# An LSTM and feed-forward kernel of two layers: the early half of layer 0's input product, x in transposed layout, and the last chunk's second network taken step by step

## The chip, the cores and the metric

The kernel runs on one core of a Trainium2 chip. The metric is the device time of one execution in microseconds, lower is better. The core has five engines that work at the same time and wait for each other by semaphores: TensorE (PE in the profile; its weight loads are PEld), VectorE (DVE), ScalarE (ACT), GpSimd (POOL) and SyncE (SP), which here only issues DMAs. Each engine takes its own instructions strictly in the order in which they are written.

## The reference, cut to what matters

x is 16 sequences of 128 steps with 128 features. Each of two layers is an LSTM over the sequence and then a feed-forward network, and each layer's result is added to its input:

```python
x = x + _L0_ffn_ref(_L0_cond_ref(x, cond_1024, ...), ...)
x = x + _L1_ffn_ref(_L1_cond_ref(x, cond_1024, ...), ...)
# the LSTM of a layer (_cond_ref)
xW = jnp.einsum('ntd,dg->tng', x, Wx) + b
def step(carry, xw_t):
    prev_h, prev_c = carry
    i, f, o, g = jnp.split(xw_t + prev_h @ Wh, 4, axis=1)
    next_c = sigmoid(f) * prev_c + sigmoid(i) * tanh(g)
    next_h = sigmoid(o) * tanh(next_c)
# the second layer's network (_L1_ffn_ref): M = 64, INNER = 16
s = jnp.einsum('btd,dm->btm', x, Win) + bin_
h = jax.nn.relu(s[..., None] * W1 + b1)
g = jnp.einsum('btmh,mh->btm', h, W2) + b2
out = jnp.einsum('btm,md->btd', g, Wout) + bout
```

The first layer's network routes each token: it scores 8 clusters (the sign of the sum of 8 signatures each) and 64 tiles, picks one tile by table interpolation and largest value, gathers that tile's small spline network and its direction from a table, adds the result to the token and normalizes it.

## The kernel before, in words

Everything stays in SBUF. The 128 steps are cut into 16 chunks of 8 steps, so a chunk is 8 x 16 = 128 tokens. The four gates of a chunk live in one PSUM tile `pre` (128 x 4 x 8 x 16), two for each layer. First the bias is written there by ScalarE (`set_bias`, L683), then the product of x with the input weights is added (`x_part`, L463, one float32 matmul of 128 columns for each gate, which the profile records as two), and then each step adds its own product with the state (`h_part`, L487: 12 small matmuls with the upper half of h, which waits for VectorE, and 8 with the lower half, which waits for GpSimd).

One step of the recurrence is a loop through four engines: TensorE's 20 matmuls, `gate_tanh` (L688, ScalarE), `lstm_mix` (L926) and `lstm_cell` (L933, VectorE), `cell_tanh_` (L692, ScalarE), `lstm_h` (L939) and `lstm_h_now` (L944, VectorE), and `low_part` (L392, GpSimd), which takes the upper half off h.

The order of the work is written out by hand. There are 20 rounds of 16 halves. Even halves hold a step of layer 0 for chunk r, odd halves a step of layer 1 for chunk r-2 (one step late, `LAG1`). Round 0 and round 1 have steps of layer 0 only, rounds 16 to 18 of layer 1 only. Between the parts of a step each engine's `fill` puts the other work of earlier chunks at places given by tables, such as

```python
L0_X_AT = [9, 10, 11, 12]
L1_X_AT = [14, 15, 17, 18]
TURN_H_AT = [3, 4]
FFN1_END_AT, TURN_X_AT, FFN1_IN_AT = 4, 3, [6, 7]
```

The numbers are halves; 17 is half 1 of the next round. So the four parts of x for layer 0's next chunk stand in halves 9 to 12, those of layer 1 in halves 14, 15, 1 and 2. x comes token by token (`x_tok`) and is turned by TensorE in half 3 (L584), copied out by ScalarE (L724). Layer 1's network of chunk c: products L514 in halves 6 and 7, `s` by ScalarE (L741), 8 relus (L700) on ScalarE and 8 sums (L1027, L1030) on VectorE spread over halves 9 to 19, the closing product L572 and L573 in half 4, the addition L1079 and the store. For the last chunk all this comes after the last step. While rounds 0 and 1 run, VectorE also prepares the weights (`set_up`, 16 pieces in the odd halves), ScalarE and GpSimd those of layer 1 (L664 to L677, L402, L404).

## Time and profile before

| what | value |
|---|---|
| time, median of 3 runs | 339.74 us (339.6 to 339.84) |
| the profiled execution | 339.49 us, of which the span of the instructions is 337.7 us |
| TensorE clock granted | 1.000 of full speed throughout |
| PE busy | 288.2 us (85%), 5739 matmuls |
| DVE busy | 261.6 us (77%) |
| ACT busy | 207.3 us (61%) |
| POOL busy | 87.9 us (26%) |
| chain that ended last, by engine | PE 68%, DVE 16%, ACT 8%, issue 3% |

The span is the time from the first to the last instruction; 1.8 us of the execution lie around it. A start time in a row is counted from the start of the span. "Idle before" in square brackets is how long the engine had stood still before that row and what released it. The chain that ended last follows the work back from the last instruction, so its shares say which engine was waited for, not which was busiest.

### The profile page before, as it was taken

What the parts mean: (1) busy time and instruction counts of PE and PEld (TensorE: products, weight loads), DVE (VectorE), ACT (ScalarE), POOL (GpSimd) and SP (SyncE); (2) the same over time, 40 slices, a digit from 0 to 9 for tenths busy, and PEclk for the clock granted to TensorE, in tenths of its full rate; (3) what the DMA queues carried; (4) which work ended last, traced back from release to release, by engine and by line L of the source; (5) the groups of instructions that cost most, each with busy time, mean ns of one, the idle gap of its engine ahead of it and who ended that gap; (6) DMA issues with size and microseconds to landing.
All of it is one profiled execution on the core that took longest, in us unless ns stands there. A gap on an engine that the chain in (4) does not pass through costs nothing.

```text
span 337.7 us, 14758 instructions
## 1 busy us (share of the span) xinstructions
PE 288.2 (85%) x5739; PEld 259.8 (77%) x5739; DVE 261.6 (77%) x1677; ACT 207.3 (61%) x858; POOL 87.9 (26%) x352
## 2 busy tenths in 40 slices
PE   4454789999999999999999999999999998857441
PEld 4343678889898989898989898989989897745330
DVE  3478668788888889898988888888888888866353
ACT  3333345577767677677777676767677766654434
POOL 2031223232322323232323232323323322221110
DMA  3310000000000000000000000000000000000000
GB/s 89 92 18 12 2 11 2 10 5 10 3 20 2 18 5 18 2 15 8 2 21 2 19 3 17 6 17 3 19 3 20 12 3 10 2 12 2 8 2 17
DMA packets 8259, 4.58 MB, mean 14 GB/s; under 512 B 2977, under 2 KB 7676, under 8 KB 8188
## 3 DMA queue, kind: packets, MB, share of 16 engines
q1 hardware_dynamic: 8028, 3.36, 3.8%
q8 instruction: 45, 0.74, 0.9%
q10 hardware_dynamic: 160, 0.27, 0.3%
q14 instruction: 26, 0.21, 0.2%
HBM read 2.57 MB, written 1.05 MB: 11 GB/s over the span
## 4 chain that ended last, share of the span: by engine, by line
PE 68%; DVE 16%; ACT 8%; issue 3%; SPq 2%; DMA 1%; ACTq 0%; DVEq 0%
PE pre L487 37%; PE pre L463 20%; PE ps_d L572 4%; DVE mixed L926 4%; ACT gates L688 4%; ACT cell_tanh L692 3%; DVE h_high L939 3%; DVE gates L933 2%; DVE inner L1030 2%; PE ps_b L624 2%; PE ps_a L502 2%; PE ps_c L520 1%; PE ps_d L514 1%; DMA gamma<-in_L_ffn_norm_gamma 1%; ACT relus L700 1%
## 5 line engine op out<-in xcount | busy, mean ns | idle before, releaser
L487 PEld LDWEIGHTS pre<-h_high,whb 128*128 128x128 bf16 x3048 | 122.9, 108 | 50.2 <-DVE h_high L939 43.2
L487 PE MATMUL pre<-h_high,whb 128*128 128x16 f16 x3048 | 128.5, 177 | 27.2 <-DVE h_high L939 26.7
L392 POOL TENSOR_TENSOR h_low<-h_now,h_high 128x16 f16<-128x16 f32 x256 | 59.3, 232 | 235.7 <-DVE h_now L944 235.7
L463 PE MATMUL pre<-x_t,wx 128*128 128x128 f32 x256 | 96.4, 487 | 0.9 <-ACT wx L658 0.6
L487 PE MATMUL pre<-h_low,whb 128*128 128x16 f16 x2032 | 95.2, 176 | 0.0
L692 ACT ACTIVATE cell_tanh<-gates 128x16 f32<-128x16 f32 x256 | 55.3, 216 | 62.6 <-DVE gates L933 51.6
L688 ACT ACTIVATE gates<-pre 128x64 f32<-128x64 f32 x256 | 57.2, 223 | 51.0 <-PE pre L487 43.4
L487 PEld LDWEIGHTS pre<-h_low,whb 128*128 128x128 bf16 x2032 | 76.0, 105 | 0.5
L926 DVE SCALAR_TENSOR_TENSOR mixed<-gates 128x48 f32<-128x48 f32 x256 | 53.9, 210 | 26.7 <-ACT gates L688 23.4
L939 DVE TENSOR_TENSOR h_high<-mixed,cell_tanh 128x16 f16<-128x16 f32 x256 | 44.9, 175 | 29.2 <-ACT cell_tanh L692 20.1
L463 PEld LDWEIGHTS pre<-x_t,wx 128*128 128x128 f32 x256 | 63.8, 313 | 1.3 <-ACT wx L658 0.7
L700 ACT ACTIVATE relus<-s,kb,kw 128x128 f32<-128x128 f32 x128 | 61.1, 483 | 0.0
L933 DVE SCALAR_TENSOR_TENSOR gates<-mixed 128x16 f32<-128x16 f32 x256 | 46.7, 182 | 5.7
L944 DVE TENSOR_TENSOR h_now<-mixed,cell_tanh 128x16 f32<-128x16 f32 x256 | 43.2, 169 | 0.0
L1030 DVE SCALAR_TENSOR_TENSOR inner<-relus,kw,inner 128x128 f32<-128x128 f32 x112 | 38.9, 347 | 1.3
L683 ACT ACTIVATE pre<-bias_q 128x256 f32<-128x256 f32 x62 | 23.7, 382 | 0.0
L572 PE MATMUL ps_d<-wout,inner 128*128 128x128 f32 x32 | 12.7, 501 | 9.6 <-DVE inner L1030 8.5
L572 PEld LDWEIGHTS ps_d<-wout,inner 128*128 128x128 f32 x32 | 8.0, 311 | 11.3 <-DVE inner L1030 11.2
L416 POOL TENSOR_TENSOR rstd<-var_eps,minus_half 128x1 f32<-128x1 f32 x16 | 10.4, 649 | 1.3
L514 PE MATMUL ps_d<-h_high,win2b 128*128 128x128 f16 x48 | 7.8, 300 | 0.4 <-DVE o_tok L1079 0.4
L520 PE MATMUL ps_c<-tableb,one_hot_t 128*128 128x193 bf16 x32 | 7.8, 346 | 0.4 <-ACT one_hot_t L730 0.4
L624 PE MATMUL ps_b<-ident,x_tok 128*128 128x128 f32 x16 | 7.6, 475 | 0.4 <-DVE x_tok L1064 0.4
(158 smaller groups left out, 275.2 us busy)
## 6 DMA issues: line engine op xcount, KB each, us to landing
x_tok<-in_x SPq DMA_DIRECT2D x16, 64.0 KB
out_x<-o_tok SPq DMA_DIRECT2D x16, 64.0 KB
wh<-in_L_cond_Wh SPq DMA_DIRECT2D x2, 256.0 KB, 3.2
wx<-in_L_cond_Wx ACTq DMA_DIRECT2D x1, 256.0 KB, 3.7
wx<-in_L_cond_Wx SPq DMA_DIRECT2D x1, 256.0 KB, 4.0
beta<-in_L_ffn_norm_beta SPq DMA_DIRECT2D x1, 64.0 KB, 3.1
gamma<-in_L_ffn_norm_gamma SPq DMA_DIRECT2D x1, 64.0 KB, 3.6
table<-in_L_ffn_directions SPq DMA_DIRECT2D x2, 32.0 KB, 2.5
```

Of the source, the lines that this page charges most:

```text
L392: nc.gpsimd.tensor_tensor(h_low[l][p][:, now], h_now[l][:, :], h_high[l][p][:, now], ALU.subtract).then_inc(part_ready[l][1], 1)
L463: pe.matmul(bank, wx[l][:, g * D:(g + 1) * D], src[:, :], start=False, stop=False, skip_group_check=True)
L487: mm = pe.matmul(pre[l][p][:, q, s], whb[l][:, wp, g * D:(g + 1) * D], h_part_of(l, was, part, before), start=False, stop=True, skip_group ...
L572: pe.matmul(ps_d[:, 0:D], inner[:, :], wout2[:, :], start=True, stop=False, skip_group_check=True)
L688: nc.scalar.activation(gates[l][:, IFO:IFO + 4], pre[l][c.parity][:, :, s], ACT.Tanh).then_inc(gates_ready[l], 1)
L692: nc.scalar.activation(cell_tanh[l][:, :], gates[l][:, CELL], ACT.Tanh, scale=0.5).then_inc(tanh_ready[l], 1)
L700: nc.scalar.activation(relus[:, j, :], s1[:, :], ACT.Relu, bias=kb1[:, j:j + 1], scale=kw1[:, j:j + 1]).then_inc(relus_ready, 1)
L926: nc.vector.scalar_tensor_tensor(out=mixed[l][:, :], in0=gates[l][:, IFO:IFO + 3], scalar=1.0, in1=gates[l][:, OPEN:CELL + 1:4], op0=ALU.a ...
L933: nc.vector.scalar_tensor_tensor(out=gates[l][:, CELL], in0=mixed[l][:, 2], scalar=0.5, in1=mixed[l][:, 1], op0=ALU.mult, op1=ALU.add).the ...
L939: nc.vector.tensor_tensor(h_high[l][c.parity][:, s * B:(s + 1) * B], mixed[l][:, 0], cell_tanh[l][:, :], ALU.mult).then_inc(part_ready[l][ ...
L944: nc.vector.tensor_tensor(h_now[l][:, :], mixed[l][:, 0], cell_tanh[l][:, :], ALU.mult).then_inc(h_ready[l], 1)
L1030: nc.vector.scalar_tensor_tensor(out=inner[:, :], in0=relus[:, j, :], scalar=kw2[:, j:j + 1], in1=inner[:, :], op0=ALU.mult, op1=ALU.add). ...
```

## The change

It makes five edits.

1. x is also laid out in memory with features first (`x_turned`), and so are the initial state, the LSTM biases and the signatures. DMAs bring them straight into the layout in which they are used; TensorE's turns (L442, L455, L457, L558, L584) and ScalarE's copies of turned x (L656, L724) go. All of x stays in one tile `x_t` of 16 chunks. `x_tok` is still loaded, for the residual alone.
2. For chunks 2 to 15 the first two of layer 0's four gate products are made in rounds 0 and 1: 14 units, each one gate for two chunks (one float32 matmul of 256 columns, into layer 1's second bank), which ScalarE copies with the bias to `x_pre` (`keep_early`). `set_early` writes them into `pre` where the bias was written. In the rounds from 1 on only two parts of x are left, in halves 10 and 12. Round 0 has its four in halves 8 to 11. Layer 1's second bank is opened at the start of round 2.
3. The cluster sums over 8 signatures move from VectorE to GpSimd (7 additions in halves 9 and 11 of round 0); the two large GpSimd subtractions for layer 1's weights move to half 13 of round 0 and half 3 of round 1, the ScalarE pieces before them move 4 to 6 halves later.
4. The DMAs on SyncE's queue are put in another order, with five for x_turned beyond the first chunk's.
5. The last chunk's second-layer network is done step by step, 16 tokens at a time, in rounds 17 and 18: product on TensorE (`last_in`), `s` on ScalarE (`last_s`), the multiplication with W1 and the addition of b1 for 8 x 16 values on GpSimd (`last_knots`, `last_bent`; for the last step on VectorE), relu times W2 and a sum over 8 and the constant on VectorE (`last_relu`, `last_sum`). The closing product goes to `ps_b` (`last_out`).

The core of the diff:

```diff
+EARLY_FROM, EARLY_GATES, GROUP = 2, 2, 2
+EARLY_AT = [(0, s) for s in (0, 1, 2, 3, 6, 7)] + [(1, s) for s in range(STEPS)]
-L0_X_AT = [9, 10, 11, 12]
+FIRST_X_AT, L0_X_AT = [8, 9, 10, 11], [10, 12]
@@ SyncE @@
-            sp.dma_start(x_tok[0][:, :], x_dram[0]).then_inc(x_loaded[0], 16)
-            sp.dma_start(cond[:, :], io["cond_1024"]).then_inc(w_cond, 16)
-            sp.dma_start(x_tok[1][:, :], x_dram[1]).then_inc(x_loaded[1], 16)
+            sp.dma_start(x_t[:, 0], io["x_turned"][:, 0]).then_inc(x_t_loaded[0], 16)
+            sp.dma_start(cond[:, :], io["cond_turned"]).then_inc(w_cond, 16)
+            sp.dma_start(x_t[:, 1:4], io["x_turned"][:, 1:4]).then_inc(x_t_loaded[1], 16)
+            sp.dma_start(x_t[:, 4:7], io["x_turned"][:, 4:7]).then_inc(x_t_loaded[2], 16)
@@ GpSimd, fill @@
-                if r.first and (half, after) in ((7, 1), (11, 1)):
+                if r.first and (half, after) in ((9, 1), (11, 1)):
...
+                    for j in range(1, 4) if half == 9 else range(4, TPC):
+                        if j > 1:
+                            pool.wait_ge(csum_step, j - 1)
+                        so_far = tiles[:, :, 0] if j == 1 else csum[:, (j + 1) % 2]
+                        nc.gpsimd.tensor_tensor(csum[:, j % 2], so_far, tiles[:, :, j], ALU.add).then_inc(csum_step, 1)
@@ GpSimd @@
+            def last_knots(t):
+                pool.wait_ge(last_s_ready, t + 1)
+                if t:
+                    pool.wait_ge(last_bent_ready, t)
+                nc.gpsimd.tensor_tensor(knots_last[:, :, :],
+                                        s1_last[:, t * B:(t + 1) * B].unsqueeze(1).to_broadcast([2 * M, HALF, B]),
+                                        kw1[:, :].unsqueeze(2).to_broadcast([2 * M, HALF, B]), ALU.mult).then_inc(last_knots_ready, 1)
...
                     fill(r, half, 0)
+                    if on_pool:
+                        last_knots(t)
                     if c.real:
                         low_part(l, c, step_)
+                    if on_pool:
+                        last_bent(t)
                     fill(r, half, 1)
@@ TensorE, fill @@
-                if half == 1 and r.first:
-                    pe.wait_ge(w_ffn0, 144)
-                    pe.transpose(ps_d[:, 0:NT], raw[:, :], ident[0:NT, 0:NT]).then_inc(turned0, 1)
+                if half % 2 == 0 and (r.n, half // 2) in EARLY_AT:
+                    early_part(EARLY_AT.index((r.n, half // 2)))
+                if (r.n, half) == (2, 0):
+                    pe.wait_ge(x_pre_ready, EARLY_UNITS)
+                    open_bank(1, 1)
+            def early_part(unit):
+                m, q = unit // EARLY_GATES, unit % EARLY_GATES
+                g, at = GATE[q], slice(EARLY_FROM + GROUP * m, EARLY_FROM + GROUP * (m + 1))
+                if unit:
+                    pe.wait_ge(x_pre_ready, unit)
+                if q == 0:
+                    pe.wait_ge(x_t_loaded[1 + (at.stop - 2) // 3], 16)
+                pe.matmul(pre[1][1][:, 0:GROUP].rearrange("d q s b -> d (q s b)"), wx[0][:, g * D:(g + 1) * D],
+                          x_t[:, at].rearrange("d c t -> d (c t)"), start=True, stop=True,
+                          skip_group_check=True).then_inc(x_pre_ps_ready, 1)
@@ ScalarE @@
-                if here == X_T_AT and (r.k is not None or r.n < CHUNKS - 1):
-                    act.wait_ge(xt_ps_ready, r.count(1, 2))
-                    nc.scalar.activation(x_t[1 - p][:, :], turn_ps, ACT.Identity).then_inc(xt_ready, 1)
+            def keep_early(unit):
+                m, q = unit // EARLY_GATES, unit % EARLY_GATES
+                act.wait_ge(x_pre_ps_ready, unit + 1)
+                nc.scalar.activation(x_pre[:, GROUP * m:GROUP * (m + 1), q],
+                                     pre[1][1][:, 0:GROUP].rearrange("d q s b -> d q (s b)"), ACT.Identity,
+                                     bias=bias_q[:, 0, q:q + 1]).then_inc(x_pre_ready, 1)
@@ VectorE, fill @@
+                t = tail_step(r, half - 2)
+                if t is not None and t < STEPS - 1:
+                    if which == 1:
+                        last_relu(t)
+                    if which == 2:
+                        last_sum(t)
+                if tail_step(r, half) == STEPS - 1 and which == 2:
+                    last_knots()
+                    last_relu(STEPS - 1)
+                    last_sum(STEPS - 1)
```

`which` and `after` number the places within a half: 0 ahead of the cell update, 1 between it and the new h, 2 and 3 behind h. `tail_step` gives the step t whose network belongs to a half: t = 0 to 5 in halves 5 to 15 of round 17, 6 and 7 in halves 1 and 3 of round 18.

TensorE, steps 4 to 7 of round 1. Before (`pre0_0` is layer 0's first bank, `h_high0_1` the upper half of h in chunk 1, `whb0` the state weights):

```order
L520 MATMUL ps_c<-tableb,one_hot_t 128x193 x2
L463 MATMUL pre0_0<-x_t0,wx0 128x128
L487 MATMUL pre0_1<-h_high0_1,whb0 128x16 x12
L487 MATMUL pre0_1<-h_low0_1,whb0 128x16 x8
L463 MATMUL pre0_0<-x_t0,wx0 128x128 x2
L487 MATMUL pre0_1<-h_high0_1,whb0 128x16 x12
L487 MATMUL pre0_1<-h_low0_1,whb0 128x16 x8
L463 MATMUL pre0_0<-x_t0,wx0 128x128
L624 MATMUL ps_b<-ident,x1_tok0 128x128
```

and now, from the same place on:

```order
L601 MATMUL pre1_1<-x_t,wx0 128x256
L576 MATMUL ps_c<-tableb,one_hot_t 128x193 x2
L543 MATMUL pre0_1<-h_high0_1,whb0 128x16 x12
L543 MATMUL pre0_1<-h_low0_1,whb0 128x16 x8
L601 MATMUL pre1_1<-x_t,wx0 128x256
L519 MATMUL pre0_0<-x_t,wx0 128x128
L543 MATMUL pre0_1<-h_high0_1,whb0 128x16 x12
L543 MATMUL pre0_1<-h_low0_1,whb0 128x16 x8
L601 MATMUL pre1_1<-x_t,wx0 128x256
L519 MATMUL pre0_0<-x_t,wx0 128x128
L683 MATMUL ps_b<-ident,x1_tok0 128x128
```

An early unit (L601) now stands ahead of the table gather (L520 before, L576 now) and ahead of each part of x, and two of the four parts of x are gone.

GpSimd, last two steps of layer 1. Before there is one instruction a step, eight in a row:

```order
L392 TENSOR_TENSOR h_low1_0<-h_now1,h_high1_0 128x16 x4
L392 TENSOR_TENSOR h_low1_1<-h_now1,h_high1_1 128x16 x8
```

and now there are three:

```order
L471 TENSOR_TENSOR knots_last<-s1_last,kw1 128x128
L423 TENSOR_TENSOR h_low1_1<-h_now1,h_high1_1 128x16
L480 TENSOR_TENSOR bent_last<-knots_last,kb1 128x128
L471 TENSOR_TENSOR knots_last<-s1_last,kw1 128x128
L423 TENSOR_TENSOR h_low1_1<-h_now1,h_high1_1 128x16
L480 TENSOR_TENSOR bent_last<-knots_last,kb1 128x128
```

So the 128-element multiplication stands ahead of the lower half of the same step's h, and the addition behind it.

VectorE, step 5 of the last chunk in layer 1 (two steps before its last):

```order
L1018 SCALAR_TENSOR_TENSOR mixed1<-gates1 128x48
L1025 SCALAR_TENSOR_TENSOR gates1<-mixed1 128x16
L1122 SCALAR_TENSOR_TENSOR inner<-relus,kw2,inner 128x128
L1187 SCALAR_TENSOR_TENSOR sums_last<-bent_last,kw2 128x128
L1031 TENSOR_TENSOR h_high1_1<-mixed1,cell_tanh1 128x16
L1036 TENSOR_TENSOR h_now1<-mixed1,cell_tanh1 128x16
L1195 TENSOR_REDUCE inner_last<-sums_last 128x16
```

L1187 and L1195 are new there; the rest stood in this order before.

## Rows read from the trace of the kernel before

**Rows 1.** Timeline of TensorE, round 11: start us, us, engine, line, operation.

```profile
212.22 0.52 PE L487 MATMUL pre<-h_high,whb 128*128 128x16 f16 x12
...
212.82 0.78 PE L463 MATMUL pre<-x_t,wx 128*128 128x128 f32 x2
...
213.38 0.51 PE L487 MATMUL pre<-h_high,whb 128*128 128x16 f16 x12
...
217.76 0.51 PE L487 MATMUL pre<-h_high,whb 128*128 128x16 f16 x12
```

**Rows 2.** Timeline, round 15, the same places, without layer 0 parts.

```profile
282.98 0.52 PE L487 MATMUL pre<-h_high,whb 128*128 128x16 f16 x12
...
285.12 0.49 PE L487 MATMUL pre<-h_high,whb 128*128 128x16 f16 x12 [0.24 <-DVE h_high L939]
...
287.72 0.35 DVE L1064 SCALAR_TENSOR_TENSOR x_tok<-centred,rstd,x_beta 128x128 f32<-128x128 f32 x1
...
288.39 0.52 PE L487 MATMUL pre<-h_high,whb 128*128 128x16 f16 x12
```

**Rows 3.** Waits: who waited for whom, us in total, times, longest us.

```profile
PEld ps_d L572 <- DVE inner L1030: 11.2, 15, 4.8
```

**Rows 4.** Timeline of TensorE, round 15, halves 3 and 4.

```profile
278.31 0.80 PE L572 MATMUL ps_d<-wout,inner 128*128 128x128 f32 x2 [0.25 <-DVE inner L1030]
```

**Rows 5.** Timeline of the start and the first two steps.

```profile
6.01 0.28 ACT L656 ACTIVATE x_t<-ps_b 128x128 f32<-128x128 f32 x1 [0.85 <-PE ps_b L455]
...
6.75 2.08 PE L463 MATMUL pre<-x_t,wx 128*128 128x128 f32 x8 [0.56 <-ACT wx L658]
...
10.45 0.18 DVE L939 TENSOR_TENSOR h_high<-mixed,cell_tanh 128x16 f16<-128x16 f32 x1 [0.28 <-ACT cell_tanh L692]
...
11.67 0.36 PE L558 MATMUL ps_d<-ident,raw 64*128 64x64 f32 x1 [2.21 <-DMA gamma<-in_L_ffn_norm_gamma]
...
11.97 0.49 PE L487 MATMUL pre<-h_high,whb 128*128 128x16 f16 x12
```

**Rows 6.** Timeline of step 4 of round 1.

```profile
36.00 0.49 PE L487 MATMUL pre<-h_high,whb 128*128 128x16 f16 x12 [0.19 <-DVE h_high L939]
...
36.62 0.48 PE L520 MATMUL ps_c<-tableb,one_hot_t 128*128 128x193 bf16 x2
...
37.14 0.23 ACT L735 ACTIVATE spline<-ps_c 128x65 f32<-128x65 f32 x1
...
37.51 0.22 ACT L692 ACTIVATE cell_tanh<-gates 128x16 f32<-128x16 f32 x1
...
37.99 0.48 PE L487 MATMUL pre<-h_high,whb 128*128 128x16 f16 x12 [0.41 <-DVE h_high L939]
```

**Rows 7.** Groups by line: out<-in, shapes, count, busy us, mean ns, idle.

```profile
L683 ACT ACTIVATE pre<-bias_q 128x256 f32<-128x256 f32 x62 | 23.7, 382 | 0.0
...
L404 POOL TENSOR_TENSOR whb<-wh,whb 128x512 bf16<-128x512 f32 x1 | 1.2, 1154 | 0.0
```

**Rows 8.** Timeline, round 2: a GpSimd operation beside one of VectorE.

```profile
61.19 0.47 POOL L424 TENSOR_TENSOR x_beta<-x_tok,beta 128x128 f32<-128x128 f32 x1
...
61.38 0.31 DVE L933 SCALAR_TENSOR_TENSOR gates<-mixed 128x16 f32<-128x16 f32 x1
```

**Rows 9.** Line view of L878: duration ns min/median/max, first and last start.

```profile
L878 DVE TENSOR_TENSOR csum<-csum,sig_t x6: 165/173/1082, 22.3 to 25.0; 128x8 f32<-128x8 f32 x6
```

**Rows 10.** Timeline of the last step of layer 1 and of the end.

```profile
325.51 0.22 ACT L688 ACTIVATE gates<-pre 128x64 f32<-128x64 f32 x1 [0.72 <-PE pre L487]
...
326.01 0.17 DVE L933 SCALAR_TENSOR_TENSOR gates<-mixed 128x16 f32<-128x16 f32 x1
...
326.56 0.17 DVE L944 TENSOR_TENSOR h_now<-mixed,cell_tanh 128x16 f32<-128x16 f32 x1
...
330.69 3.09 DVE L1030 SCALAR_TENSOR_TENSOR inner<-relus,kw,inner 128x128 f32<-128x128 f32 x7
...
334.77 0.29 DVE L1079 TENSOR_TENSOR o_tok<-ps_d,x_tok 128x128 f32<-128x128 f32 x1 [0.99 <-PE ps_d L573]
```

More of the change, by code:

```diff
@@ L67 @@
 BIAS0_AT, BIAS1_AT = [(3, 0), (6, 0)], [(4, 0), (5, 0)]
+LAST = CHUNKS - 1
+TAIL_OUT = 2 * LAG1 + 3
 BANKS = [(0, 0), (0, 1), (1, 0), (1, 1)]
@@ L74, in steps_at, with tail_step @@
     return [n for n, place in enumerate(places) if place == (half, which)]
+def tail_step(r, half):
+    n = (r.n - LAST - 2) * 2 * STEPS + half - 2 * LAG1 - 3
+    return n // 2 if n % 2 == 0 and 0 <= n < 2 * STEPS else None
 class Chunk:
@@ L708, in fill @@
                     prepare_lstm1(half)
-                if here in BIAS0_AT and (r.k is not None or r.n < CHUNKS - 1):
-                    set_bias(0, 1 - p, BIAS0_AT.index(here))
+                if half % 2 == 1 and not late and (r.n, half // 2) in EARLY_AT:
+                    keep_early(EARLY_AT.index((r.n, half // 2)))
+                if here in BIAS0_AT and r.n < CHUNKS - 1:
+                    if here == BIAS0_AT[0] and r.n + 1 >= EARLY_FROM:
+                        set_early(r - -1)
+                    else:
+                        set_bias(0, 1 - p, BIAS0_AT.index(here))
                 if here in BIAS1_AT and c0.real:
@@ L742, in fill, with last_s @@
                 for c, at in ((c1, half), (c2, half + 2 * STEPS)):
-                    if c.real and (at, late) in RELU_AT:
+                    if c.real and c.n < LAST and (at, late) in RELU_AT:
                         relu(c, RELU_AT.index((at, late)))
+            def last_s(t):
+                act.wait_ge(last_s_ps_ready, t + 1)
+                now = slice(t * B, (t + 1) * B)
+                nc.scalar.activation(s1_last[:, now], ps_a[:, now], ACT.Identity, bias=bin2[:, :]).then_inc(last_s_ready, 1)
             def body(r):
@@ L751, in body @@
                         gate_tanh(l, c, step)
+                    t = tail_step(r, half)
+                    if t is not None:
+                        last_s(t)
                     fill(r, half, 0)
```

248 lines of the change are left out of this document (155 added, 93 removed).

## The prediction

> **What bounds the kernel now.** I read the chain of waits first: two thirds of it are TensorE, nearly all in the steps' own products and in the parts of x. That says that TensorE is waited for, not that a shorter TensorE makes a shorter round. So I went to TensorE's timeline of a steady round. In [rows 1] the product of step 9 starts at 212.22, its part of x 0.60 later at 212.82, the next step's product at 213.38: a part of x holds TensorE for 0.56 us, and nothing is idle between the rows. From half 9 to half 14 it is 217.76 - 212.22 = 5.54 us.
>
> The kernel has its own test of this. Round 15 prepares no further chunk of layer 0, so halves 9 to 12 have no part of x there. [Rows 2] show the same stretch: 288.39 - 282.98 = 5.41 us. Four parts of 0.56 us went and 0.13 us came of it. The row at 285.12 shows why: TensorE stood idle for 0.24 and waited for h, 2.14 us after the product two halves before. The loop of one layer (matmuls, ScalarE, VectorE twice, ScalarE, VectorE) is nearly as long as two halves of TensorE. At the end of the stretch half 14 has to wait for the normalized token (VectorE, 287.72) to be turned. So a steady round is bound twice, by TensorE and, 2% behind, by the recurrence.
>
> In rounds 0 and 1 and from round 16 on only one layer runs: there the recurrence alone decides, with a step of 37.99 - 36.00 = 1.99 us [rows 6], of which TensorE is needed for 0.62 (36.62 - 36.00). The start and the end are plain chains.
>
> **The change part by part.** The sum is made against the profiled execution, 339.49 us; the median of the runs is 0.25 higher.
>
> *The start.* ScalarE stood idle for 0.85 us until x was turned, then copied it (0.28), and only then scaled the weights that TensorE's first product waited for [rows 5]. Both go: about 1.0 us earlier. The first h was there at 10.45 + 0.18 = 10.63, but TensorE stood in front of the turning of the signatures, which waited 2.21 us for a DMA, and began the next step at 11.97: 1.3 us. No wait of that kind is added on TensorE; x for chunks 1 to 3 comes by the fourth DMA and is wanted only after the first step. Together -2.3 us, between -1.3 (the weights turn out late) and -3.0.
>
> *An early unit.* No row has a float32 matmul of 256 columns. Eight records of 128 columns took 2.08 us [rows 5], two took 0.78 [rows 1]: 1.30 / 6 = 0.22 us for each, of which two make a product. With twice the columns 4 x 0.22 = 0.87, and with the 0.56 - 0.43 = 0.13 that a switch costs it is 1.0 us. Bounds: 0.56 (no dearer than 128 columns) and 1.12 (twice). I take 1.0, as the rows grow with the columns.
>
> *Round 0.* Six units: 0.62 + 1.0 = 1.62 in a step of 1.99. TensorE's idle time hides them, and would until a unit took 1.37. ScalarE's copies (0.38 each by the bias rows of the same size [rows 7]) come after the cell tanh and before the next gate tanh, where it is idle. VectorE loses the cluster sums; of their six additions one took 1082 ns instead of 173 [rows 9], beside a GpSimd subtraction of 1154 ns [rows 7]. That subtraction now falls into round 1, the other one behind the sums. I take -0.4 for the round, between -1.0 and +0.8.
>
> *Round 1.* Eight units, one a step, and here the cover ends. Step 0: the scores come 1.0 later, but VectorE's set-up of the table is later still: 0. Step 2: the 1154 ns subtraction now stands beside the table's casts and the routing, which already hold up the mix: +1.0. Step 4: the gather (36.62) stands behind a unit, so ScalarE's copy of it goes from 37.14 to 38.14, and the cell tanh of the step, which is queued behind that copy, from 37.51 to 38.37: +0.9 [rows 6]. Step 5: 0.62 + 1.0 + 0.56 = 2.2 against 1.99: +0.2. Step 6 has a unit, a part and the turned x1: +0.5. Step 7 a unit and two parts for layer 1, 0.62 + 1.0 + 0.56 + 0.43 = 2.6: +0.6. Opening the bank ahead of round 2's scores: +0.2. Sum +3.4, between +1.2 (units of 0.56, the subtraction hidden) and +5.0.
>
> *Rounds 2 to 14.* Two parts of x go in each of 13 rounds. Their own time is 13 x 1.12 = 14.6 us, but [rows 2] say what even four are worth: 0.13, so 13 x 0.13 = -1.7 us. The two parts that stay, in halves 10 and 12, find the 0.24 us of idle time there. Bounds 0 and -2.5 (0.19 a round). The turning of x in half 3 and its copy go too. TensorE already waits for VectorE's sum ahead of the closing product, 11.2 us in 15 times, 4.8 of them at the end [rows 3]; in round 15, which turns nothing, it just waits 0.25 more [rows 4]. So: 0.
>
> *Steps 1 to 7 of layer 1's last chunk.* A step's cell update starts 326.01 - 325.51 = 0.50 after its gate tanh [rows 10]. The new `s` follows that tanh on ScalarE, so `last_knots` on GpSimd starts some 0.40 after 325.51, and takes 0.47 by the nearest row, an operation of the same 128 x 128 size [rows 8]. It lies over the cell update. What that does is in [rows 8]: the update that began at 61.38 beside GpSimd's 61.19 to 61.66 took 0.31 instead of 0.17 and ended with it. Here it would end at 0.93 instead of 0.67 behind the gate tanh: +0.25 a step, x 7 = 1.7 us. `last_relu` (0.35 by the sums of that size) then stands between cell update and h, where VectorE otherwise waits 0.28 for the tanh: 6 x 0.05 = 0.3. In two of these halves an `inner` of chunk 14 stands there as well: 2 x 0.3. Sum +2.6, between +0.9 (no collision) and +7.4 (GpSimd's work takes as long as 512 columns do, 1154 ns).
>
> The Trainium skill bears on this ("SBUF — State Buffer", section "Who interferes with whom"): a VectorE instruction with two inputs in SBUF and a GpSimd instruction that reads SBUF exclude each other, and the one that started first keeps the ports to its end. For the cell update the row at 61.38 agrees, 0.31 us. By the rule the mix, which has two such inputs as well, could also hold `last_knots` back; a step would then lose some 0.4 instead of 0.25, and the sum would be 1.1 us higher.
>
> *The end.* From h at 326.56 to the last addition at 334.77 it was 8.2 us, with eight relus and eight sums of 128 tokens [rows 10]. Now `s` of the last 16 tokens is there 1.0 after 326.56, relu and sum of step 6 take to 1.7, and then four dependent operations follow, each 3.09 / 7 = 0.44: 3.5. From the end of the sums at 330.69 + 3.09 = 333.78 to the addition at 334.77 it was 1.0. Together 4.5 instead of 8.2: -3.7, between -2.5 and -4.5. Chunk 14's store goes out 1 us ahead of the last and is no queue for it.
>
> Sum: -2.3 - 0.4 + 3.4 - 1.7 + 2.6 - 3.7 = -2.1 us. 339.49 - 2.1 = 337.4 for an execution like the profiled one, 337.6 us beside the median.
>
> **The rivals.** *No collisions.* If GpSimd and VectorE share what they need without waiting, the last steps cost 0.9 instead of 2.6 and step 2 of round 1 nothing: 2.7 us less, 334.9. For it: five of the six additions in [rows 9] show no stretch. Against it: [rows 8, 9]. 0.22.
>
> *GpSimd's network for the last chunk is the new bound* (slower). Both operands of `last_knots` are broadcast; if it takes 0.95, halfway between 0.47 and 1.154, each of the seven cell updates ends 0.48 later: +3.4, 341.0 us. It decides from about 0.77 us (2.1 / 7 more than 0.47) on. For it: GpSimd's subtractions are the slowest per column here, and the update must wait for the whole of it. Against it: 128 x 128 in 0.47, with plain operands. 0.16.
>
> *The early work eats the gain.* Step lengths in round 1 add up as at the upper bound, +5.0 instead of +3.4: 339.2, no difference. TensorE's order has no slack there and ScalarE's copies come before what the routing waits for. 0.12.
>
> *x was the bound after all.* If fewer parts of x gave each steady round its full 1.12, the time would be near 325. [Rows 2] exclude it; nothing is left for it in the chances.
>
> **How the numbers follow.** The forecast (337.6, its own range 336.2 to 339.0) has 0.50. A difference of 0.2%, 0.7 us, is what a measurement of this kernel can tell. Faster: 0.48 of the forecast's 0.50, and 0.22 of the first rival, 0.70. Same: 0.02 and 0.10 of the third rival, 0.12. Slower: 0.16 and 0.02: 0.18. The range runs from the first rival to the slower one, 334.8 to 340.8, which leaves about one in six outside.
>
> **What would show it.** Right: the first product starts near 5.7 us and the second step near 9.5; units take about 1.0 us; in round 1 the cell tanh of step 4 waits for the copied gather; a steady round is 0.1 to 0.2 us shorter, and halves 9 to 14 take 5.4 us; in rounds 17 and 18 the cell updates of seven steps are about 0.4 us long and end with `last_knots`; from the last h to the last addition it is 4.5 us. Wrong: a steady round that is shorter by more than 0.3 us (TensorE was the bound) or longer (something waits for `set_early`); cell updates of 0.17 us in the last steps (first rival), or `last_knots` above 0.8 us (second).

## The result, and the profile after

The changed kernel takes 335.37 us (median of 4 runs, 335.35 to 335.88), the kernel before 339.67 beside it: a ratio of 0.9877, 95% interval 0.9866 to 0.9889, faster by 4.3 us (1.2%). The forecast was 337.6, 2.1 us faster. The direction was right, and most of the places; the size was half of what came.

From the page of the profile after:

```profile
span 333.6 us, 14768 instructions
...
PE 286.3 (86%) x5727; PEld 250.6 (75%) x5727; DVE 262.6 (79%) x1679; ACT 207.0 (62%) x855; POOL 96.4 (29%) x373
...
PEclk9999985555555555555555555555555555555555
...
PE 50%; DVE 29%; ACT 14%; issue 5%; DMA 1%; POOL 1%; POOLq 0%; DVEq 0%
```

TensorE's share of the chain fell from two thirds to a half, and VectorE's nearly doubled. The line of the clock is the surprise, and it has to be read with care: it says full speed up to about 47 us and half from then on, yet the kernel became faster. The durations tell which level it really was.

Timeline of TensorE after, around the change of level and in a steady round (start us, us, engine, line, operation):

```profile
36.91 1.20 PE L601 MATMUL pre<-x_t,wx 128*128 128x256 f32 x2
37.90 0.64 PE L519 MATMUL pre<-x_t,wx 128*128 128x128 f32 x2
38.33 0.51 PE L543 MATMUL pre<-h_high,whb 128*128 128x16 f16 x12
...
40.90 0.68 PE L601 MATMUL pre<-x_t,wx 128*128 128x256 f32 x2
41.41 0.61 PE L519 MATMUL pre<-x_t,wx 128*128 128x128 f32 x4
42.27 0.46 PE L543 MATMUL pre<-h_high,whb 128*128 128x16 f16 x12 [0.25 <-DVE h_high L1031]
...
70.16 0.77 PE L519 MATMUL pre<-x_t,wx 128*128 128x128 f32 x2
70.72 0.51 PE L543 MATMUL pre<-h_high,whb 128*128 128x16 f16 x12
```

and the view by windows (PE, PEld, DVE, ACT, POOL busy; the granted clock; DMA):

```profile
38.00:40.00 2.00, 2.00 (x26) 1.78 (x25) 1.32 (x7) 0.91 (x4) 1.05 (x3) 1.00 0.00 0
40.00:42.00 2.00, 2.00 (x30) 1.76 (x28) 1.33 (x8) 1.18 (x6) 0.21 (x1) 1.00 0.00 0
42.00:44.00 2.00, 1.53 (x33) 1.31 (x32) 1.08 (x7) 0.84 (x5) 0.69 (x2) 1.00 0.00 0
44.00:46.00 2.00, 1.70 (x47) 1.58 (x47) 1.20 (x9) 0.73 (x5) 0.22 (x1) 1.00 0.14 41
46.00:48.00 2.00, 1.56 (x41) 1.34 (x41) 1.83 (x14) 1.40 (x6) 0.82 (x3) 0.76 0.00 0
48.00:50.00 2.00, 1.55 (x41) 1.43 (x41) 1.83 (x15) 1.41 (x7) 0.49 (x2) 0.50 0.00 0
```

The same two matmuls of an early unit take 1.20 us at 36.91 and 0.68 at 40.90, though both stretches are recorded as 1.00. At a recorded 0.50 (70.16) a part of x takes 0.77 and a product 0.51, just what they took in the kernel before under a recorded 1.00 [rows 1]. So the kernel before ran at the lower level (1.2 GHz) throughout, and the 1.000 shown for it ahead of the prediction is no evidence of the higher one. The changed kernel rose to 2.4 GHz at about 40.2 us, after rows from 38 on in which TensorE had no gap, and fell back near 47.1, in round 2 (0.76 as the mean of 46 to 48 us), after two rows (42 to 46 us) in which it was busy for 1.5 to 1.7 of 2.00 us. The forecast had nothing of this.

The difference between the two executions, from the start of TensorE's products (after minus before), beside the forecast's terms:

| Place | forecast | measured |
|---|---|---|
| start, to the first step after the start | -2.3 | -2.84 |
| rest of round 0 | -0.4 | -0.65 |
| round 1 | +3.2 | +1.77 |
| rounds 2 and 3 (with the bank's opening, +0.2) | -0.06 | -0.65 |
| rounds 4 to 14 | -1.4 | -0.10 |
| rounds 15, 16 | 0 | +0.33 |
| last steps of layer 1 | +2.6 | +1.69 |
| from the last h to the end | -3.7 | -3.65 |
| sum | -2.1 | -4.10 |

Round 1 after, step by step: 2.08, 2.17, 3.52, 2.14, 2.77, 2.03, 2.07, 1.87; before: 1.99, 2.25, 2.52, 2.13, 1.99, 1.99, 2.06, 1.95. The two long ones:

```profile
28.25 1.15 POOL L444 TENSOR_TENSOR whb<-wh,whb 128x512 bf16<-128x512 f32 x1
28.25 1.22 DVE L1005 COPY tableb<-table_p 64x193 bf16<-64x193 bf16 x1
28.76 0.22 ACT L785 ACTIVATE gates<-pre 128x64 f32<-128x64 f32 x1 [0.49 <-PE pre L543]
...
30.46 0.20 DVE L1018 SCALAR_TENSOR_TENSOR mixed<-gates 128x48 f32<-128x48 f32 x1
...
34.14 1.20 PE L601 MATMUL pre<-x_t,wx 128*128 128x256 f32 x2
...
35.13 0.53 PE L576 MATMUL ps_c<-tableb,one_hot_t 128*128 128x193 bf16 x2
35.70 0.23 ACT L834 ACTIVATE spline<-ps_c 128x65 f32<-128x65 f32 x1 [1.06 <-PE ps_c L576]
35.83 0.21 ACT L789 ACTIVATE cell_tanh<-gates 128x16 f32<-128x16 f32 x1
```

Line numbers of the changed kernel differ from those before: L601 is the early unit, L519 a part of x, L543 a product with the state, L576 the gather.

In step 2 the gate tanh runs at 28.76, and its mix comes 1.7 us later: VectorE is in a copy of 64x193 that lasts as long as GpSimd's subtraction beside it. In step 4 the gather stands behind the unit (34.14 to 35.13: the unit takes TensorE 0.99), ScalarE waits 1.06 for it, and the cell tanh behind it.

The last steps, and the end:

```profile
315.67 0.22 ACT L785 ACTIVATE gates<-pre 128x64 f32<-128x64 f32 x1 [0.92 <-PE pre L543]
...
316.16 0.40 POOL L471 TENSOR_TENSOR knots_last<-s_last,kw 128x128 f32<-128x128 f32 x1 [0.60 <-ACT s_last L849]
316.17 0.42 DVE L1025 SCALAR_TENSOR_TENSOR gates<-mixed 128x16 f32<-128x16 f32 x1
316.62 0.22 ACT L789 ACTIVATE cell_tanh<-gates 128x16 f32<-128x16 f32 x1 [0.16 <-DVE gates L1025]
...
326.11 0.17 DVE L1036 TENSOR_TENSOR h_now<-mixed,cell_tanh 128x16 f32<-128x16 f32 x1
...
329.18 0.28 DVE L1165 TENSOR_TENSOR o_tok<-ps_d,x_tok 128x128 f32<-128x128 f32 x1
...
330.26 0.29 DVE L1165 TENSOR_TENSOR o_tok<-ps_b,x_tok 128x128 f32<-128x128 f32 x1 [0.80 <-PE ps_b L704]
```

`last_knots` starts 0.01 us ahead of the cell update, and the update takes 0.42 instead of 0.17 and ends with it: the picture of [rows 8].

### The profile page after: what moved, and what is told of

It is laid out like the page before. It is cut to its first block, busy times and chain, and to the rows that moved or that the text cites. A ratio compares the mean times of both kernels' runs of the same rounds, so it can differ in the third digit from the quotient of the medians.

```text
span 333.6 us, 14768 instructions
## 1 busy us (share of the span) xinstructions
PE 286.3 (86%) x5727; PEld 250.6 (75%) x5727; DVE 262.6 (79%) x1679; ACT 207.0 (62%) x855; POOL 96.4 (29%) x373
## 4 chain that ended last, share of the span: by engine, by line
PE 50%; DVE 29%; ACT 14%; issue 5%; DMA 1%; POOL 1%; POOLq 0%; DVEq 0%
PE pre L543 26%; PE pre L519 13%; ACT cell_tanh L789 7%; DVE mixed L1018 6%; DVE h_high L1031 6%; DVE gates L1025 5%; ACT gates L785 4%; PE ps_d L642 3%; PE ps_b L683 2%; DVE inner L1122 2%; PE ps_a L558 2%; DVE h_now L1036 2%; DVE one_hot L1107 2%; PE pre L601 1%; DVE y L1143 1%
## 5 line engine op out<-in xcount | busy, mean ns | idle before, releaser
L543 PEld LDWEIGHTS pre<-h_high,whb 128*128 128x128 bf16 x3048 | 118.2, 108 | 58.6 <-DVE h_high L1031 52.2
L543 PE MATMUL pre<-h_high,whb 128*128 128x16 f16 x3048 | 127.4, 177 | 30.3 <-DVE h_high L1031 30.1
L423 POOL TENSOR_TENSOR h_low<-h_now,h_high 128x16 f16<-128x16 f32 x256 | 60.4, 236 | 221.7 <-DVE h_now L1036 221.7
L543 PE MATMUL pre<-h_low,whb 128*128 128x16 f16 x2032 | 95.6, 176 | 0.0
L543 PEld LDWEIGHTS pre<-h_low,whb 128*128 128x128 bf16 x2032 | 75.5, 105 | 1.1
L519 PE MATMUL pre<-x_t,wx 128*128 128x128 f32 x200 | 73.2, 477 | 1.8 <-ACT wx L740 1.4
L797 ACT ACTIVATE relus<-s,kb,kw 128x128 f32<-128x128 f32 x120 | 57.9, 482 | 0.0
L1025 DVE SCALAR_TENSOR_TENSOR gates<-mixed 128x16 f32<-128x16 f32 x256 | 48.1, 188 | 5.7
L519 PEld LDWEIGHTS pre<-x_t,wx 128*128 128x128 f32 x200 | 49.3, 308 | 2.7 <-ACT wx L740 1.7
L1122 DVE SCALAR_TENSOR_TENSOR inner<-relus,kw,inner 128x128 f32<-128x128 f32 x105 | 36.4, 347 | 0.8 <-issue 0.5
L765 ACT ACTIVATE pre<-bias_q 128x256 f32<-128x256 f32 x48 | 18.3, 382 | 0.0
L601 PE MATMUL pre<-x_t,wx 128*128 128x256 f32 x28 | 16.3, 684 | 0.0
L576 PE MATMUL ps_c<-tableb,one_hot_t 128*128 128x193 bf16 x32 | 7.8, 347 | 0.4 <-ACT one_hot_t L829 0.4
```

The lines of the kernel that those rows point to most:

```text
L423: nc.gpsimd.tensor_tensor(h_low[l][p][:, now], h_now[l][:, :], h_high[l][p][:, now], ALU.subtract).then_inc(part_ready[l][1], 1)
L519: pe.matmul(bank, wx[l][:, g * D:(g + 1) * D], src, start=False, stop=False, skip_group_check=True)
L543: mm = pe.matmul(pre[l][p][:, q, s], whb[l][:, wp, g * D:(g + 1) * D], h_part_of(l, was, part, before), start=False, stop=True, skip_group ...
L797: nc.scalar.activation(relus[:, j, :], s1[:, :], ACT.Relu, bias=kb1[:, j:j + 1], scale=kw1[:, j:j + 1]).then_inc(relus_ready, 1)
L1025: nc.vector.scalar_tensor_tensor(out=gates[l][:, CELL], in0=mixed[l][:, 2], scalar=0.5, in1=mixed[l][:, 1], op0=ALU.mult, op1=ALU.add).the ...
L1122: nc.vector.scalar_tensor_tensor(out=inner[:, :], in0=relus[:, j, :], scalar=kw2[:, j:j + 1], in1=inner[:, :], op0=ALU.mult, op1=ALU.add). ...
```

## The experiments

In all of them the kernel before was run beside, at 339.5 to 339.8. Times are medians; positions come from the profiled executions. One thing has to be known for all: the moment at which TensorE rises differs from execution to execution of one kernel by a step or more, and with it the time by up to some 0.8 us.

### Without the early half

```
-EARLY_AT = [(0, s) for s in (0, 1, 2, 3, 6, 7)] + [(1, s) for s in range(STEPS)]
-FIRST_X_AT, L0_X_AT = [8, 9, 10, 11], [10, 12]
+EARLY_AT = []
+FIRST_X_AT, L0_X_AT = [8, 9, 10, 11], [9, 10, 11, 12]
```

> The kernel after without the early half of layer 0's input product: no early units, from round 1 on all four parts of x in halves 9 to 12 as in the kernel before, bias set twice per chunk, all four banks opened at the start. Everything else as after. Theory: the early units cost 0.8 us in round 1 (step 4), each steady round gains 0.075 us from having two parts less (13 rounds, 1.0 us), and it is the units that brought TensorE to the high level for 40.2 to 47.5 us, worth about 1.5 us. Then this kernel stays at the low level, and takes 335.4 - 0.8 + 1.0 + 1.5 = 337.1 us. Rival: the rise has nothing to do with the units (another placing of the start brings it too); then it rises here as well and the time is 335.4 - 0.8 + 1.0 = 335.6.

336.14 us (335.71 to 336.19). No execution has a recorded change of the clock (1.000 throughout), and the matmuls of the parts of x take 421 ns by the median between 36 and 46 us, where after the rise they take 275 in the changed kernel: the lower level, no rise. Step 4 is back at 1.99. Steady rounds take 17.68 us, as in the kernel before (17.69), against 17.61. So the theory holds in its steps: the rise came in all four executions with the units and in none without them, and the units cost 0.78 in step 4. They don't bring it every time: two of four executions of the experiment with halves 9 and 11, which has the units too, don't rise. The sum was 1.0 too high, and what failed in it is the 1.5 us for the higher level. The early half as a whole is worth 0.8 by the medians, but only 0.3 between the two profiled executions (335.71 and 335.37).

### Without the last chunk's network per step

```
 def tail_step(r, half):
-    n = (r.n - LAST - 2) * 2 * STEPS + half - 2 * LAG1 - 3
-    return n // 2 if n % 2 == 0 and 0 <= n < 2 * STEPS else None
+    return None
```

and the limits `c.n < LAST` taken away.

> The kernel after with the last chunk's second network as before (eight relus and eight sums of 128 tokens after the last h), all else as after. Theory: the network per step costs 1.7 us in the last seven steps of layer 1 (each cell update ends with last_knots) and saves 4.1 us behind the last h: 335.4 - 1.7 + 4.1 = 337.8, with steps of 2.0 us and cell updates of about 0.17 us in rounds 17 and 18. Rival: the longer steps at the end have another cause (the level of the clock, the order of the rounds) and stay at 2.1 to 2.35: then 339.5.

338.76 us (338.11 to 338.91). The profiled execution (338.11) is the same as after to the hundredth in rounds 16 and 17 up to 308.09; from there the steps take 2.48, 1.95, 1.99, 1.99, 1.99, 2.02 and 2.03 instead of 2.48, 2.20, 2.10, 2.23, 2.24, 2.35 and 2.32. The last product starts 1.47 earlier, the span is 2.3 longer (335.9). So the network per step costs 1.5 us in the steps, saves 3.8 behind the last product and is worth 2.3 in all; the theory had 1.7, 4.1 and 2.4. The medians lie 3.4 apart. Of the other 1.1, some 0.4 lies outside of the span (338.11 - 335.9 = 2.2 us in this kernel, 335.37 - 333.6 = 1.8 after), and the other executions are 0.35 to 0.8 longer than the profiled one. I have no shown cause for either.

### `last_knots` behind the low part

```
-                    if on_pool:
-                        last_knots(t)
                     if c.real:
                         low_part(l, c, step_)
+                    if on_pool:
+                        last_knots(t)
```

> The kernel after with one exchange on GpSimd in the last chunk's steps: the low part of h first, last_knots behind it. Theory (the cell update waits for last_knots): last_knots now runs while VectorE has nothing to do, steps fall from 2.1-2.35 back to 2.0-2.05, 335.4 - 1.4 = 334.0. Rival 1 (the time is lost to last_relu and last_sum on VectorE, not to GpSimd): nothing changes, 335.4. Rival 2 (last_knots meets the mix of the next step instead, which then waits): 335.0 to 335.8.

334.89 us (334.84 to 335.46). From 308.98, the same product as 308.09 above, to the last one at 323.75 it is 14.77 us instead of 15.92, 1.15 less. The timeline of one step:

```profile
319.73 0.40 POOL L471 TENSOR_TENSOR knots_last<-s_last,kw 128x128 f32<-128x128 f32 x1
320.20 0.40 POOL L480 TENSOR_TENSOR bent_last<-knots_last,kb 128x128 f32<-128x128 f32 x1
...
320.50 0.21 DVE L1018 SCALAR_TENSOR_TENSOR mixed<-gates 128x48 f32<-128x48 f32 x1 [0.22 <-ACT gates L785]
320.74 0.18 DVE L1025 SCALAR_TENSOR_TENSOR gates<-mixed 128x16 f32<-128x16 f32 x1
```

Both operations of GpSimd now run while VectorE waits for TensorE and ScalarE, and the cell update takes 0.18. The collision is the cause of 1.15 of the 1.5 to 1.7 us; the last two steps keep 2.13 and 2.22, since `last_bent` is late there and the mix takes 0.34. Of the gain 0.36 is given back behind the last product, where the network of step 6 now comes later (333.7 - 323.75 = 9.95 us to the end, instead of 9.59). That leaves 0.8, of which the medians show 0.5; the rise, which in the profiled execution came later (round 2 starts at 42.94 instead of 42.27), blurs it by as much as the rest.

### Unit behind the gather, subtraction in four pieces

```
-                if half % 2 == 0 and (r.n, half // 2) in EARLY_AT:
+                if half % 2 == 0 and (r.n, half) != (1, 8) and (r.n, half // 2) in EARLY_AT:
...
+                if (r.n, half) == (1, 8):
+                    early_part(EARLY_AT.index((1, 4)))
...
-                if r.n == 1 and (half, after) == (3, 1):
+                if r.n == 1 and after == 1 and half in (3, 5, 7, 9):
+                    cols = slice(D * (3, 5, 7, 9).index(half), D * ((3, 5, 7, 9).index(half) + 1))
```

together with the edit of the experiment before.

> The kernel after with three changes whose effects fall into different places: (1) last_knots behind the low part of h, as in c_knots_late, (2) the early unit of step 4 of round 1 behind the gather instead of ahead of it, (3) GpSimd's subtraction of 128x512 for layer 1's weights in round 1 cut into four of 128x128, behind the low part of h in steps 1 to 4 of round 1. Theory: (2) gives back the 0.78 us by which step 4 is too long, (3) the 1.0 us of step 2 (the mix no longer stands beside a subtraction of 1.15 us), (1) 1.15 us in the last steps; 335.4 - 2.9 = 332.5 us. Rival to (2): the gather isn't what holds the cell tanh of step 4, which then stays at 2.8 us. Rival to (3): step 2 is long by the table's casts, as in the kernel before (2.5), and by the pieces, each of which takes 0.3 from its step: 3.2 and 3 x 0.3 more, nothing gained. With both rivals 334.2.

333.01 us (332.96 to 333.51), 2.4 less than after: 0.72 in step 2, 0.78 in step 4, 0.8 at the end. Step 2 takes 2.80 instead of 3.52, step 4 1.99 instead of 2.77; steps 1, 3 and 5 are as they were. The timeline:

```profile
28.10 0.42 POOL L445 TENSOR_TENSOR whb<-wh,whb 128x128 bf16<-128x128 f32 x1
28.11 0.49 DVE L1008 COPY tableb<-table_p 64x193 bf16<-64x193 bf16 x1
...
33.80 0.23 ACT L837 ACTIVATE spline<-ps_c 128x65 f32<-128x65 f32 x1
...
34.17 0.21 ACT L792 ACTIVATE cell_tanh<-gates 128x16 f32<-128x16 f32 x1
```

The cell tanh no longer stands behind a late copy, and the table's copy takes 0.49 us beside a piece of 0.42, where it took 1.22 beside the whole subtraction. Both rivals fall, the one on step 2 not wholly: 0.3 us of the 1.0 stay. The time is 0.5 above the 332.5 of the theory: step 2 gave 0.3 less and the last steps with the end 0.35 less than it counted.

### Parts of x in halves 9 and 11

```
-FIRST_X_AT, L0_X_AT = [8, 9, 10, 11], [10, 12]
+FIRST_X_AT, L0_X_AT = [8, 9, 10, 11], [9, 11]
```

> The kernel after with the two parts of x of a steady round in halves 9 and 11 instead of 10 and 12. Theory: in the kernel after steps 9 to 14 take 5.48 us against 5.41 where there is no part at all; half 10's part stands behind a product that has already waited 0.35 us for h. In half 9, where VectorE and GpSimd have nothing of the normalization yet, it finds idle time: 0.05 us per round less, 334.8. Rival: the two halves of layer 0 and layer 1 have the same idle time, so 335.4, or halves 9 and 11 (with the product of layer 1 ahead of them) have less and it is 0.1 a round slower, 336.7.

335.05 us (334.46 to 335.27). A steady round takes 17.55 instead of 17.61 us, as the theory said. The four executions give something better: two of them have no change of the clock on record (335.22 and 335.27), two a mean clock as in the changed kernel (0.571 and 0.572; 334.46 and 334.88). The same kernel on the same chip: the rise is worth 335.25 - 334.67 = 0.6 us on average, 0.8 in one of the two and 0.4 in the other.

### One unread matmul in most halves

```
+                if 2 <= r.n <= 15 and 4 <= half:
+                    pe.wait_ge(gelu_ready, c0.count(1, 1))
+                    pe.matmul(ps_a[:, 0:512], identb[:, :], whb[0][:, 0, 0:512], start=True, stop=True, ...)
```

> The kernel after with one more matmul, whose result nobody reads, in each of halves 4 to 15 of rounds 2 to 15: bf16, 128x128 weights, 512 columns, 168 in all. Theory A (TensorE fell back to the low level at 47.5 us because too little went through it, and more work keeps it high): the granted clock stays 1.00 through the steady rounds, products of h take 0.46 instead of 0.60 us, a round is then bound by the recurrence and takes 16.4 to 17.0 us instead of 17.61; 14 rounds: 318 to 328 us. Theory B (the level doesn't follow from this): the fillers cost their own time at the low level, some 0.4 us each by an estimate, less the 0.24 us of idle time in two halves: 3 to 5 us per round, 380 to 400 us.

332.99 us (332.19 to 333.81): 168 additional matmuls, each 0.38 us at the higher level and 0.59 at the lower, make the kernel 2.4 us faster. By windows:

```profile
126.00:132.00 6.00, 5.68 (x135) 4.94 (x133) 5.46 (x33) 4.32 (x19) 1.73 (x7) 1.00 0.09 25
132.00:138.00 6.00, 5.14 (x114) 4.27 (x113) 5.06 (x40) 3.43 (x16) 1.57 (x7) 0.73 0.00 1
```

Where the level stays high a round takes 17.00 us (113.63 to 130.63); the clock comes and goes, mean 0.812. Theory A holds in its direction; the size (318 to 328) needed a level that holds.

### The same in nearly every half

> As g_filler, but with the additional matmul in every half but one of rounds 2 to 15, and in every half of rounds 16 to 19. Theory A (the level follows from how much goes through TensorE, and g_filler's falls back to the low level come from halves 0 to 3, which had none): the clock stays at the high level from round 2 to the end, each steady round takes 17.0 us as the undisturbed ones of g_filler did, and the steps after round 16 take 1.9 instead of 2.0 us: 322 to 325 us. Theory B (the falls come in any case): the added work costs more at the low level than it brings, 334 us or more.

332.73 us (330.63 to 334.76), 8 us above the 322 to 325 of theory A. The profiled execution, the fastest, holds the higher level from 54 to 293 us, with rounds of 17.0; before and behind it falls (47.5, 293 and 307 us). The last six steps, at the lower level with a matmul more in each half, take up to 2.39. And the end of this kernel isn't that of the changed one:

```profile
321.96 0.29 DVE L1172 TENSOR_TENSOR o_tok<-ps_b,x_tok 128x128 f32<-128x128 f32 x1 [0.80 <-PE ps_b L711]
...
322.99 5.60 PE L615 MATMUL pre<-whb,identb 128*128 128x512 bf16 x23 [0.22 <-issue]
```

The unread matmuls of the halves behind the closing product run on until 328.6, when the last addition has long been done. From its start to the end of the span it is 328.8 - 321.96 = 6.9 us, where the changed kernel takes 3.3. So 3.6 us of the miss are these matmuls and nothing of the clock. With the round 1 and last-step edits:

> k_combo and g2_filler_all together. If both theories hold and the places are apart, 322 to 325 less 2.9 = 319 to 322 us; if only that of k_combo, 331 or more.

332.09 us (329.98 to 333.46), 10 us above the expectation. The profiled execution (333.38) fell near 48, 65, 83 and 134 us and again from 294. The matmuls behind round 15 are a loss twice: from the middle of round 16 to the last product it takes 25.6 us instead of 24.8, and from the last addition (323.14) to the end of the span (331.6) 8.4 instead of 3.3, again with unread matmuls alone. The second is 5.1 us, about half of the miss.

### The matmuls placed by those falls

```
+                if 2 <= r.n <= 15:
+                    if half >= 3:
+                        pe.wait_ge(gelu_ready, c0.count(1, 1))
+                        spare = ps_a[:, :]
+                    else:
+                        spare = pre[0][1 - p][:, :].rearrange("d q s b -> d (q s b)")
+                    for _ in range(2 if (r.n == 2 and half < 8) or half == 3 else 1):
+                        pe.matmul(spare, identb[:, :], whb[0][:, 0, :], start=True, stop=True, ...)
```

> k_combo with the unread matmuls in rounds 2 to 15 alone (none in the last steps, where k2_combo_filler had steps of 2.37 us against 1.99), one in each half, two in half 3 of each round and two in each of halves 0 to 7 of round 2, because k2_combo_filler fell to the low level near 48, 65 and 133 us, shortly after rounds began. Theory: with these places filled the clock stays at the high level from round 2 to 15, rounds of 17.0 us, and the last steps are those of k_combo: 290.9 at round 16's second half less 0.5 to 1.0 for the falls, + 24.8 + 9.9 to the end and 1.9 us outside of the span: 326.5 us, between 325.5 and 328. Rival: the falls don't depend on what stands there, and rounds go back to 17.4 to 18 in places: 329 to 332.

325.62 us (325.44 to 326.09), 9.7 us less than the changed kernel and 13.9 less than the one before (ratio 0.9592, 0.9578 to 0.9606), where 326.5 was expected. Between the profiled executions of this kernel and the one before it are 8 us, and the placing is the smaller part: 5.1 are the end without unread matmuls, 2.0 rounds 2 to 15, 0.5 the time until round 2, 0.3 the way from round 16 to the last addition. By windows:

```profile
46.00:52.00 6.00, 5.88 (x134) 4.28 (x133) 4.86 (x40) 3.84 (x19) 1.72 (x7) 1.00 0.02 4
...
60.00:130.00 70.00, 68.51 (x1529) 55.59 (x1526) 60.73 (x417) 49.76 (x216) 21.33 (x82) 1.00 0.04 10
...
288.00:294.00 6.00, 3.14 (x64) 2.26 (x63) 4.24 (x26) 3.63 (x14) 1.48 (x5) 0.50 0.02 4
```

The level holds through the steady rounds, which take 17.0 us (the first two 16.7 and 16.5, two later ones 0.25 and 0.35 more), and the last steps are those without additional matmuls. With the parts of x in halves 9 and 11:

> m_filler_edges with the two parts of x in halves 9 and 11. At the high level TensorE has idle time in all of these halves, so: no difference to m_filler_edges, within 0.5 us. Rival: the 0.06 us per round that the places gave at the low level come here too, 0.8 us less.

325.74 us (325.66 to 326.29): no difference, as the theory said. At the higher level TensorE isn't what a round waits for: with 12, 15 or 17 unread matmuls in it a round takes the same 17.0 us, and from 91 to 125 us of the kernel with the placed ones the steps' own products, the parts of x and the unread matmuls are 23% of the chain that ended last, where products and parts are 72% in the kernel before from 100 to 200.

### VectorE's program moved by 24 instructions

The changed kernel's rounds 7, 11 and 15 are 0.35 us longer than the others, each with a gap like this one:

```profile
134.16 0.35 DVE L1122 SCALAR_TENSOR_TENSOR inner<-relus,kw,inner 128x128 f32<-128x128 f32 x1 [0.26 <-issue]
```

Without the early half the kernel has the same three gaps (134.01, 215.03 and 276.15), the kernel before has none.

```
+            for n in range(24):
+                nc.vector.memset(unread[:, n:n + 1], 0.0)
             dve.wait_ge(w_bias0, 16)
```

> The kernel after with 24 small memsets of an unread tile at the start of VectorE's program, where it waits for the first DMA until 3.84 us anyway. It asks about the gaps of 0.26 us put down to issue on VectorE (134.16, 214.83 and in round 15), which make three rounds 0.35 us longer. Theory (they hang on the place of an instruction in VectorE's program, as its fetch would): they move by 24 instructions to other halves, and where they fall into idle time the rounds lose nothing, time 335.4 - 1.0 to 335.4. Rival (they belong to what the instruction does or waits for): the same three halves show them.

335.62 us (335.57 to 335.82). The gaps are elsewhere:

```profile
110.62 0.35 DVE L1125 SCALAR_TENSOR_TENSOR inner<-relus,kw,inner 128x128 f32<-128x128 f32 x1 [0.26 <-issue]
...
251.94 0.35 DVE L1125 SCALAR_TENSOR_TENSOR inner<-relus,kw,inner 128x128 f32<-128x128 f32 x1 [0.26 <-issue]
...
293.55 0.35 DVE L1125 SCALAR_TENSOR_TENSOR inner<-relus,kw,inner 128x128 f32<-128x128 f32 x1 [0.26 <-issue]
```

Three steady rounds are longer again, but others (5, 10 and 13), and by 0.15 to 0.2 instead of 0.35. Two of them have a gap of 0.26; the third gap, at 293.55, stands in round 16, where a step takes 2.89 instead of 2.53 us. The gaps hang on the place in VectorE's program, not on what the instruction does. That they are the fetching of instructions would fit, and isn't shown. The steady rounds gain 0.5 us and the step of round 16 gives 0.36 of it back; the median shows no gain, and the rise came later here as well (round 2 at 42.90).

## Why the prediction was wrong in size, step by step

The direction and most of the mechanisms came, and the sum missed by half: -4.1 us instead of -2.1 between the profiled executions. The step that failed is the cost of the early units in round 1, steps 5 to 7, put at +1.3 and measured at 0.0: it added a switch that doesn't come and took TensorE at the lower level for given. The start (0.5 us too small), rounds 2 and 3 (0.6) and the last steps (0.9 too dear) were mis-sized in the same direction, and rounds 4 to 16 by 1.6 the other way, without which the miss would have been larger still.

*What bounds it.* Held. A steady round lost 0.08 us by two parts of x less (0.13 forecast), and where TensorE runs at the higher level and has time to spare, a round is still 17.0 us: the recurrence is the second bound, 3 to 4% behind, where [rows 2] gave 2%. The loop's own products are 0.05 us shorter at that level (0.46 and 0.51), so at the lower one the two bounds lie closer.

*The start* (-2.3 forecast, -2.84 measured): the scaled weights are there at 5.21 instead of 6.75, 1.5 us rather than the 1.0 counted. The missing half is ScalarE's setting of the bias, which starts at 4.12 instead of 4.57: it waited for TensorE to open the banks, which stood behind the turning of the bias; the working had taken out only the turning and the copy of x. The 1.3 for the signatures came as counted.

*Round 1* (+3.2 forecast, +1.77 measured) is the step that failed most. Step 2 (+1.0) and step 4 (+0.9, measured +0.78) came, and by the causes named. The +1.3 for steps 5 to 7 didn't: step 5 takes 0.61 + 0.99 + 0.43 = 2.03, since a part of x behind a unit has no switch and costs 0.43 and not 0.56. Steps 6 and 7 would be 2.21 and 2.43, as the executions show in which TensorE still ran at the lower level (the shifted VectorE program: 40.47 - 38.26 and 42.90 - 40.47), and were 2.07 and 1.87 at the higher one. So even at the lower level the three steps would have cost 0.04 + 0.15 + 0.48 = 0.7 and not 1.3, and the rise took off the rest. That the units brought it is what the kernel without them shows. The working took TensorE's durations as fixed.

*Rounds 2 and 3* (-0.06 forecast, -0.65 measured): mainly the same cause, products of 0.46 instead of 0.51 up to 47.1 us. By an estimate the clock has some 0.4 to 0.5 of it: without the early half, and at the lower level, the two rounds take 34.55 us, with the early half and the rise 33.92, and two parts less are worth 0.08 a round. That the +0.2 for the bank's opening didn't come is in it too.

*Rounds 4 to 16* (-1.4 forecast, +0.23 measured): 0.075 us a round came instead of 0.13, and three gaps of 0.26 on VectorE, of which the prediction had nothing, cost 1.0. The step "the two parts that stay find the idle time" was half right:

```profile
69.50 0.49 PE L543 MATMUL pre<-h_high,whb 128*128 128x16 f16 x12 [0.35 <-DVE h_high L1031]
70.16 0.77 PE L519 MATMUL pre<-x_t,wx 128*128 128x128 f32 x2
70.72 0.51 PE L543 MATMUL pre<-h_high,whb 128*128 128x16 f16 x12
```

TensorE waits 0.35 us ahead of a part that then holds it for 0.56; halves 9 to 14 take 73.88 - 68.40 = 5.48. Taking away the turning of x brought nothing, as forecast.

*The last steps* (+2.6 forecast, +1.69 measured): the collision at the cell update was named rightly and is shown by moving it; it cost 0.25 in six of seven steps. Too high were the 0.3 for `last_relu`, which takes 0.28 and fits into the wait for the tanh, and the 0.6 for the two `inner`.

*The end* (-3.7 forecast, -3.65 measured): to the last addition it is 330.26 - 326.11 = 4.15 instead of 4.5. From that addition to the end of the span it is 3.3 us, some 0.4 more than before (337.7 - 334.77 = 2.93 [rows 10]). Chunk 14's addition now stands 1.08 us ahead of the last one, and not 6.6, but "no queue for it" isn't refuted by that. Without the network per step the additions are as far apart as before:

```profile
326.07 0.29 DVE L1162 TENSOR_TENSOR o_tok<-ps_d,x_tok 128x128 f32<-128x128 f32 x1 [0.99 <-PE ps_d L642]
...
332.64 0.29 DVE L1162 TENSOR_TENSOR o_tok<-ps_d,x_tok 128x128 f32<-128x128 f32 x1 [1.00 <-PE ps_d L642]
```

and from the last one to the end it is still 335.9 - 332.64 = 3.3. So the 0.4 comes from something else in the changed kernel, and its cause is open.

The rivals: that nothing collides is excluded by the timeline and by two experiments; 334.9, its time, was close for another reason. `last_knots` took 0.40, far from the 0.77 from which it would have decided (halfway between 0.47 and 1.154 is 0.81 and not 0.95; with it that rival would have been 340.0 us). The rule drawn from the Trainium skill ("SBUF — State Buffer", section "Who interferes with whom") shows here in the cell update, 0.42 us beside it, and once the other way: at 314.27 `last_knots` met a `last_relu` that had started 0.03 earlier, and took 0.51. The early work did not eat the gain, though perhaps only with the help of the clock: of the 0.8 us by which the medians differ the rise is 0.4 to 0.8 by an estimate from the pairs of the experiment with halves 9 and 11, so without it the early half would be worth little or nothing.

## What to carry to other kernels

Compare the durations of one matmul form between stretches before the column of the clock is believed, and before TensorE's times are taken as fixed: added work on it may be cheaper than its own time, and in a kernel with a recurrence beside a TensorE at the lower level, matmuls that nobody reads can pay, as long as none of them stands behind the last product, where they cost 3.6 and 5.1 us. Put GpSimd's work right behind what it does for the recurrence, where VectorE waits for TensorE and ScalarE, and in short pieces; and a unit of new work behind, not ahead of, whatever another engine is already waiting for.
